# Attention output in parts of two banks with row statistics by part, and feed-forward rows transposed into two banks

### What does this kernel compute?

```python
q = x1 . Wq + bq;  k = Wk . x2 + bk;  v = Wv . x2 + bv      # x1, x2: 256 x 512 per core, q and k 32 wide
x = v @ softmax(q @ k, axis=2).T + x1                       # 256 tokens x 512
xa = ln(x); sx = shifted(xa) - xa
xxx = tanh((xa + sx*maa_x) @ maa_w1) @ maa_w2               # five mixes
xk, xw, xv, xr, xg = xa + sx*(maa_stack + xxx)
w = exp(-exp(time_decay + tanh(xw @ td_w1) @ td_w2)); r, k, v = xr@Wr.T, xk@Wk.T, xv@Wv.T; g = silu(xg@Wg.T)
out_t = r_t (u*k_t v_t + s);  s = k_t v_t + w_t*s           # scan over 256 tokens, 32 heads of 16
x1 = x + (group_norm(out) * g) @ Wo.T
xc = ln(x1); sx2 = shifted(xc) - xc
xk2 = xc + sx2*ffn_maa_k; xr2 = xc + sx2*ffn_maa_r
return x1 + sigmoid(xr2 @ Wfr.T) * (relu(xk2 @ Wfk.T)**2 @ Wfv.T)
```

### Which lines change?

The output of each half goes to two banks, cut at column group 3 for half 0 (384 and 128 columns) and at group 2 for half 1 (256 and 256). The residual and `bn_stats` run once for each part, and `bn_aggr` joins them. Half 1's output is four column groups instead of four matmuls of 512 columns: two ahead of half 0's transposes, one and a half behind them in place of four fill matmuls, and the last two matmuls between those of `front_w1_first`. The copies 1 and 3 of `exp_T` go from VectorE to ScalarE, the four sums over `Wv` follow each other on VectorE, and `first_state` moves behind the first part of half 1. At the other end `back_xcT(1)` writes slots 2 and 3 into bank 0 and signals after two transposes, and ScalarE's `back_xc(1)` waits for each pair.

```diff
--- before.py
+++ after.py
@@ -37,6 +37,7 @@
 EPS = 1e-5
 LAST_COLS = 160
 FILL = 128
+OUT_ENDS = ((3, 4), (2, 4))
 
 
 VECS = ["ln1_w", "ln1_b", "maa_x", "time_decay", "u", "gn_w", "gn_b", "ln2_w", "ln2_b", "ffn_k", "ffn_r"]
@@ -58,7 +59,7 @@
 AT = {use: i for i, use in enumerate(FRONT)}
 
 
-FILLS = {"load": 12, "shift": 4, "h": 2, "fk": 4}
+FILLS = {"load": 12, "h": 2, "fk": 4}
 
 _INS = ["wqk", "bqk", "ctx", "x", "wv", "consts", "heads", "state", "maa_w1", "maa_w2", "td_w1", "td_w2",
         "Wv", "Wk", "Wr", "Wg", "Wo", "Wfk", "Wfr", "Wfv"]
@@ -113,7 +114,7 @@
 
 
         xn = sb("xn", P, NH, E)
-        ln_stat, ln_mv, ln_var, ln_rstd = sb("ln_stat", P, NH, 6), sb("ln_mv", P, NH, 2), sb("ln_var", P, NH), sb("ln_rstd", P, NH)
+        ln_stat, ln_mv, ln_var, ln_rstd = sb("ln_stat", P, NH, 12), sb("ln_mv", P, NH, 2), sb("ln_var", P, NH), sb("ln_rstd", P, NH)
         xa, sx = sb("xa", P, SL, ROW), sb("sx", P, SL, TOK)
         h_a = sb("h_a", P, TOK)
         low_act = sb("low_act", DD + DM + 1, TOK)
@@ -156,11 +157,21 @@
         decay_bank = (bank[5], bank[1])
         var_of, rstd_of = xcT_bank[:, 0:T], xcT_bank[:, T:2 * T]
         fr_bank, fv_bank = (bank[0], xcT_bank), (bank[5], bank[1])
+
+        def xcT_of(h, s):
+            return bank[0] if h > 0 and s >= PAIR else xcT_bank
+
         fk_bank = (bank[2], bank[7], bank[3], bank[4])
         shift_bank = wo_bank
         FV_COLS = (slice(0, E - LAST_COLS), slice(E - LAST_COLS, E))
-        q_bank, k_bank, out_bank, value_bank = bank[0], bank[1], (bank[4], bank[5]), (bank[6], bank[7])
+        q_bank, k_bank, out_bank, value_bank = bank[0], bank[1], ((bank[4], bank[2]), (bank[5], bank[3])), (bank[6], bank[7])
         score_bank, attnT_bank = bank[2:6], bank[0:4]
+
+        def out_of(h, n):
+            return out_bank[h][n >= OUT_ENDS[h][0]][:, n * P:(n + 1) * P]
+
+        def out_part(h, q):
+            return slice(0 if q == 0 else OUT_ENDS[h][0] * P, OUT_ENDS[h][q] * P)
 
         def slots(ps):
             return ps[:, :].rearrange("p (s t) -> p s t", t=T)
@@ -393,21 +404,15 @@
                     last = nc.tensor.transpose(attnT_bank[n][:, m * P:(m + 1) * P], exp_n[:, n, m * P:(m + 1) * P], ident)
                 last.then_inc(attnT_filled, 1)
 
-            def attention_out(h, n):
+            def attention_out(h, n, ms=range(NT)):
 
                 pe.wait_ge(exp_ready, NT)
                 pe.wait_ge(vT_ready, 2)
                 pe.wait_ge(attnT_ready[n], 1)
-                for m in range(NT):
-                    last = mm(out_bank[h][:, n * P:(n + 1) * P], vT[:, m, toks(h)], exp_T[:, n, m * P:(m + 1) * P], start=(m == 0), stop=(m == NT - 1))
-                if n == NT - 1:
+                for m in ms:
+                    last = mm(out_of(h, n), vT[:, m, toks(h)], exp_T[:, n, m * P:(m + 1) * P], start=(m == 0), stop=(m == NT - 1))
+                if n + 1 in OUT_ENDS[h] and ms[-1] == NT - 1:
                     last.then_inc(attn_filled, 1)
-
-            def attention_out_wide(h):
-
-                for m in range(NT):
-                    last = mm(out_bank[h][:, :], vT[:, m, toks(h)], exp_T[:, :, m * P:(m + 1) * P], start=(m == 0), stop=(m == NT - 1))
-                last.then_inc(attn_filled, 1)
 
             def claim(h, use):
 
@@ -430,6 +435,8 @@
                 for s in range(SL):
                     pe.wait_ge(xx_ready, s + 1)
                     last = mm(ps[:, 0:T], maa_w1[:, s, 0:P], xx[:, s, :], start=(s == 0), stop=(s == SL - 1))
+                    if s < PAIR:
+                        attention_out(1, NT - 1, range(PAIR + s, PAIR + s + 1))
                 last.then_inc(front_filled, 1)
 
             def front_w1(h):
@@ -626,7 +633,7 @@
                     pe.wait_ge(xk2_ready, SL)
                     pe.wait_ge(xr2_scaled, SL)
                 pe.wait_ge(gate_ready, 1)
-                pe.wait_ge(x_mid_ready, h + 1)
+                pe.wait_ge(x_mid_ready, 2 * (h + 1))
                 mm(wo_bank[:, :], ident, x_res[:, h, :], start=True, stop=False)
 
             def back_wo(h):
@@ -638,9 +645,12 @@
 
             def back_xcT(h):
                 pe.wait_ge(xn2_ready, h + 1)
-                for s in range(SL):
-                    last = nc.tensor.transpose(slots(xcT_bank)[:, s, :], xn2[:, h, s * P:(s + 1) * P], ident)
-                last.then_inc(xcT_filled, 1)
+                if h > 0:
+                    pe.wait_ge(th_ffn_ready, 1)
+                for s in range(SL):
+                    last = nc.tensor.transpose(slots(xcT_of(h, s))[:, s, :], xn2[:, h, s * P:(s + 1) * P], ident)
+                    if s % PAIR == PAIR - 1:
+                        last.then_inc(xcT_filled, 1)
 
             def back_shift(h):
 
@@ -708,9 +718,11 @@
             attention_transpose(NT - 1)
             for n in range(1, NT):
                 attention_out(0, n)
-            attention_out_wide(1)
+            attention_out(1, 0)
+            attention_out(1, 1)
             front_xnT(0)
-            fill(FILLS["shift"])
+            attention_out(1, 2)
+            attention_out(1, 3, range(0, PAIR))
             front_w1_first()
             fill(FILLS["h"])
             mix(0, MIX_V, MIX_W, MIX_K, MIX_R)
@@ -787,13 +799,8 @@
                 invert(2)
                 attn_copy(0)
                 invert(3)
-                attn_copy(1)
-                value_sums(0)
-                value_sums(1)
-                attn_copy(3)
-                value_sums(2)
-                value_sums(3)
-                first_state()
+                for s in range(SL):
+                    value_sums(s)
 
             def key_weights():
 
@@ -806,11 +813,14 @@
                     dve.wait_ge(w_landed["Wv"], 16)
                 v.tensor_reduce(value_sum[:, s, :], w_proj["Wv"][:, s, :, :].rearrange("p o (g h) -> p h o g", h=H), AX_XY, ALU.add).then_inc(value_summed, 1)
 
+            def first_state_sum():
+
+                dve.wait_ge(w_state, 16)
+                v.tensor_reduce(state_sum[:, :], state0.rearrange("p (s j) -> p s j", j=D), AX_X, ALU.add).then_inc(state_summed, 1)
+
             def first_state():
 
-                dve.wait_ge(w_state, 16)
                 of = state0.rearrange("p (s j) -> p s j", j=D)
-                v.tensor_reduce(state_sum[:, :], of, AX_X, ALU.add).then_inc(state_summed, 1)
                 dve.wait_ge(state_summed, 1)
                 v.scalar_tensor_tensor(pairs[:, :, :, 0].rearrange("p (s c) r -> p s (c r)", s=SL), state_sum[:, :].unsqueeze(2).to_broadcast([P, SL, D]), -1.0 / D, of, ALU.mult, ALU.add)\
                     .then_inc(row0_ready, 1)
@@ -827,11 +837,14 @@
                 dve.wait_ge(attnT_filled, n + 1)
                 v.tensor_copy(exp_T[:, n, :], attnT_bank[n][:, :]).then_inc(attnT_ready[n], 1)
 
-            def attention_residual(h):
-
+            def attention_residual(h, q):
+
+                part = out_part(h, q)
                 dve.wait_ge(w_const, 16)
-                dve.wait_ge(attn_filled, h + 1)
-                v.scalar_tensor_tensor(x_res[:, h, :], out_bank[h][:, :], bv[:, h:h + 1], x_in[:, h, :], ALU.add, ALU.add).then_inc(x_mid_ready, 1)
+                dve.wait_ge(attn_filled, 2 * h + q + 1)
+                v.scalar_tensor_tensor(x_res[:, h, part], out_bank[h][q][:, part], bv[:, h:h + 1], x_in[:, h, part], ALU.add, ALU.add).then_inc(x_mid_ready, 1)
+                dve.wait_ge(x_mid_ready, 2 * h + q + 1)
+                v.bn_stats(ln_stat[:, h, q * 6:q * 6 + 6], x_res[:, h, part]).then_inc(stat_ready, 1)
 
             def normalise(dst, h, mean, inv_std, done):
 
@@ -839,9 +852,7 @@
                                 mean, inv_std, ALU.subtract, ALU.mult).then_inc(done, 1)
 
             def front_ln(h):
-                dve.wait_ge(x_mid_ready, h + 1)
-                v.bn_stats(ln_stat[:, h, :], x_res[:, h, :]).then_inc(stat_ready, 1)
-                dve.wait_ge(stat_ready, h + 1)
+                dve.wait_ge(stat_ready, 2 * (h + 1))
                 v.bn_aggr(ln_mv[:, h, :], ln_stat[:, h, :]).then_inc(mv_ready, 1)
                 if h == 0:
                     return
@@ -1122,11 +1133,15 @@
             dve.wait_ge(consts_set, CONSTS_SET)
             key_weights()
             attention()
-            attention_residual(0)
+            attention_residual(0, 0)
+            attention_residual(0, 1)
             front_ln(0)
+            first_state_sum()
             front_ln_apply(0)
-            attention_residual(1)
+            attention_residual(1, 0)
+            first_state()
             front_tokens(0)
+            attention_residual(1, 1)
             front_ln(1)
             mix_values()
             mix(0, MIX_W)
@@ -1395,11 +1410,13 @@
                     a(xr2[:, s, 1:T], slots(shift_bank)[:, s, 1:T], ACT.Copy, scale=ffn_vecs[:, 1, s:s + 1]).then_inc(xr2_scaled, 1)
 
             def back_xc(h):
-                act.wait_ge(xcT_filled, h + 1)
                 if h == 0:
+                    act.wait_ge(xcT_filled, SL // PAIR)
```

(8 more changed lines are left out.)

### Where does the old version spend its time?

The page is one execution under the profiler, slowest core; times in us unless marked ns, Lnnn a source line. Parts: engine busy times, 40 slices in busy tenths (PEclk is TensorE's granted clock), DMA queues, the critical chain, the costliest instruction groups (busy, mean ns, idle before and its releaser), DMA issues.

```text
span 131.7 us, 2399 instructions; the slowest of 8 cores (130.9 to 131.7 us)
## 1 busy us (share of the span) xinstructions
PE 121.4 (92%) x864; PEld 90.5 (69%) x864; DVE 98.3 (75%) x198; ACT 58.2 (44%) x144; POOL 62.4 (47%) x60
## 2 busy tenths in 40 slices
PE   6978989979998999999999899989799988989991
PEld 6834787558857989998794758935587353569460
DVE  2002899788989799999999999797899946359213
ACT  4010943476353961105250654593999144141410
POOL 0000539406000549999999999999991000100000
PEclk9999999999999999999999999999999999999999
DMA  1999999996044593035440000000000000000202
GB/s 37 169 303 298 276 356 325 312 341 274 12 83 81 167 316 162 0 63 107 75 80 2 0 0 5 0 2 0 0 5 0 0 0 0 0 0 5 80 0 80
DMA packets 7175, 13.22 MB, mean 100 GB/s; under 512 B 1051, under 2 KB 5147, under 8 KB 6140
## 3 DMA queue, kind: packets, MB, share of 16 engines
q1 hardware_dynamic: 7164, 13.07, 34.1%
HBM read 10.97 MB, written 0.52 MB: 87 GB/s over the span
## 4 chain that ended last, share of the span: by engine, by line
issue 37%; PE 20%; POOL 17%; DVE 11%; DMA 5%; ACT 5%; SPq 2%; POOLq 1%; DVEq 0%
POOL pairs L1552 9%; DMA wv<-in_wv 5%; POOL products_now L1545 4%; DVE shift_diff L807 3%; PE bank L673 3%; PE bank L468 3%; PE bank L620 3%; POOL vT L1545 2%; PE bank L698 2%; ACT vrep L1210 2%; SPq L303 2%; PE bank L487 2%; ACT xa L1239 1%; DVE exp_T L828 1%; DVE xn L838 1%
## 5 line engine op out<-in xcount | busy, mean ns | idle before, releaser
L990 DVE TENSOR_TENSOR_SCAN pairs<-bank,pairs 128x260 f32<-128x260 f32 x32 | 20.2, 679 | 0.2
L1003 DVE TENSOR_TENSOR states<-pairs,bank 128x2048 f32<-128x2048 f32 (+1 forms) x9 | 17.4, 1929 | 0.7 <-DVE pairs L990 0.4
L1545 POOL TENSOR_TENSOR products_now<-vrep,ctx_in 128x1024 f32<-128x1024 f32 x7 | 16.6, 2364 | 2.3 <-DVE pairs L973 1.9
L1545 POOL TENSOR_TENSOR vT<-vrep,ctx_in 128x1024 f32<-128x1024 f32 x7 | 16.8, 2400 | 0.7 <-POOL pairs L1552 0.7
L1575 POOL TENSOR_SCALAR vrep<-vrep,sum_inv 128x512 f32<-128x512 f32 x4 | 2.7, 693 | 14.4 <-DVE sum_inv L824 14.4
L354 PE MATMUL bank<-ones 128*128 128x128 f32 x44 | 8.3, 361 | 1.0 <-DVE pair_decay L1120 1.0
L354 PEld LDWEIGHTS bank<-ones 128*128 128x128 f32 x44 | 7.7, 268 | 1.5 <-DVE pair_decay L1120 1.0
L479 PEld LDWEIGHTS bank<-xm,Wg 128*128 128x128 f32 x64 | 7.4, 192 | 1.4 <-issue 1.4
L636 PE MATMUL bank<-Wo,exp_T 128*128 128x512 f32 x16 | 7.3, 602 | 1.0 <-DVE exp_T L1043 0.5
L479 PE MATMUL bank<-xm,Wg 128*128 128x128 f32 x64 | 7.5, 276 | 0.6 <-ACT pair_decay L1270 0.6
L1501 POOL TENSOR_TENSOR ln_rstd<-ln_var,half_neg 128x1 f32<-128x1 f32 x1 | 0.6, 557 | 15.6 <-DVE ln_var L1071 15.6
(11 more groups left out here) (202 smaller groups left out, 271.7 us busy)
## 6 DMA issues: line engine op xcount, KB each, us to landing
vrep<-v_sb SPq DMA_DIRECT2D x24, 64.0 KB, 2.1
Wv<-in_Wv SPq DMA_DIRECT2D x1, 1024.0 KB, 10.6
Wk<-in_Wk SPq DMA_DIRECT2D x1, 1024.0 KB, 12.6
Wr<-in_Wr SPq DMA_DIRECT2D x1, 1024.0 KB, 15.0
Wg<-in_Wg SPq DMA_DIRECT2D x1, 1024.0 KB, 17.2
Wo<-in_Wo SPq DMA_DIRECT2D x1, 1024.0 KB, 20.2
Wfk<-in_Wfk SPq DMA_DIRECT2D x1, 1024.0 KB, 21.9
Wfr<-in_Wfr SPq DMA_DIRECT2D x1, 1024.0 KB, 7.5
```

The source lines that it names most:

```text
L990: v.tensor_tensor_scan(st, w, st, 0.0, ALU.mult, ALU.add).then_inc(scanned, 1)
L1003: v.tensor_tensor(out, st, r_row, ALU.mult).then_inc(prod_ready, n)
L1545: g_.tensor_tensor(*kv_operands(h, c), ALU.mult).then_inc(pool_kv_ready, 1)
```

### How long did it take before?

| | |
|---|---|
| time, 3 runs | 133.24 us median (133.01 to 134.9) |
| the profiled execution's own time, and its span | 133.57 us, 131.7 us |
| spans of the cores | 130.9 to 131.7 us |
| TensorE matmul busy | 121.4 us, 92% |
| VectorE busy | 98.3 us, 75% |
| GpSimd busy | 62.4 us, 47% |
| ScalarE busy | 58.2 us, 44% |
| mean granted TensorE clock of the cores | 0.997 to 1.0 |

### What was expected?

The prediction took VectorE as the limit at the attention's end: 1.2 us won there plus 0.15 us at the other end make 1.35 us, so 133.24 becomes 131.9 us, range 131.2 to 132.8.

### Faster or slower?

Change in run time: -0.92%.

The changed kernel took 132.44 us in the median, the kernel before 133.56 us in the runs beside it, 20 of each; the ratio is 0.9908 (95% interval 0.9879 to 0.9937), within 2% as forecast. By this ratio it is 1.2 us less, and 0.8 to 1.6 us by the interval. All ratios here leave out executions in a slower state of the chip (three of the changed kernel's 20, which its median includes).

A forecast was written before the change was run, and what follows sets the result against it.

The forecast's parts named there:

- VectorE is the limit at the attention's end: At the attention's end PE has half 0's output at 21.65, but VectorE starts the residual only at 22.22 us.
- The statistics end 1.2 us earlier: Half 0's residual and statistics: the first part's end near 22.0, the second's near 22.5 us, 1.2 us earlier.
- So the 1.2 us survives: From half 0's statistics to the value mix: half 1's added work fits into waits, so the 1.2 us gain is kept.
- Half 1's later part fits into the idle time ahead of the value mix: Ahead of the value mix: half 1's second part with statistics adds some 0.2 us, where 0.43 us was idle.
- The scan starts and ends earlier by the same amount: Scan: PE, VectorE and GpSimd form one chain fed by the normalised rows, so it should move earlier by 1.2 us.
- The pairwise signal at the end is worth 0.15 us: At the other end: ScalarE's first slot comes about 0.3 us earlier, but PE waited only 0.18 us, so 0.15 us counted.
- The way to a slower kernel that was named: Half 1's statistics and value mix: smaller parts and ScalarE's longer list cause two waits of about 1 us each, giving 134.0 us.

### Why was the prediction right in its time, and which steps missed?

The forecast was 131.9 us with a range of 131.2 to 132.8, 1.35 us less than before. Measured were 132.44 us and a ratio of 0.9908 (0.9879 to 0.9937), 1.2 us less. The main cause is the one forecast: VectorE's list stood between the attention and the layer norm of half 0, and with the residual and statistics sooner the value projection behind them started 0.70 us earlier, of the 1.08 us that the kernel's end gained. With two copies and the first state moved off it, and with the statistics done in parts that begin when three of four column groups are there, the joined statistics were ready 0.98 us earlier (6.92 instead of 7.90 us after VectorE's first copy of `exp_T`). Both halves of that are needed. With the parts kept and the copies and the first state put back on VectorE, the statistics came 0.34 us later than before (8.24). With the moves kept and half 0's output in one part again, they came 0.33 us earlier (7.57), and the kernel with the parts ended a further 0.33 us ahead of that one (112.52 against 112.85).

- **VectorE is the limit at the attention's end: right.** The residual started 1.34 us earlier, at 4.88 us instead of 6.22 after the first copy, as the sum over durations had it (about 4.9). VectorE's sums were done at 4.60, and it then waited 0.28 us for PE's third column group, so with the change PE is the limit at this place.
- **The statistics end 1.2 us earlier: mis-sized, 0.98.** The parts have more fixed time than was counted: from the first part's residual to the end of the second part's statistics 1.6 us were forecast and 1.79 measured. Residual, statistics and joining take 2.04 us in parts (0.62, 0.56, 0.33, 0.29 and 0.21, partly overlapping) and 1.68 us in one piece.
- **"So the 1.2 us survives": the step that failed.** The normalisation right behind the statistics took 1.05 us instead of 0.72, and 0.33 us were lost there. Brought forward by 0.98 us, it now met GpSimd's last centring of `Wv`, whose end had come forward by only 0.60 (8.07 instead of 8.67 us after the first copy). When that one operation was put behind the normalisation, this took 0.72 us, and the last output operation ended 0.30 us earlier (112.22 instead of 112.52 us after the first copy). The prediction had looked at what each engine waits for, and not at what runs beside an operation on another engine.
- **Half 1's later part fits into the idle time ahead of the value mix: right.** The idle time fell from 0.43 to 0.15 us, and the projection started 0.70 us earlier where the transposes had started 0.65 earlier.
- **The scan starts and ends earlier by the same amount: missed by 0.16 us, to the good.** VectorE kept 0.70 us of lead through most of the scan, and had about 0.85 in its last part. GpSimd's products into `vT` took 2.36 us instead of 2.39. The cause is not in the schedule. The wider `ln_stat` moves every later buffer by 48 bytes; given to the kernel before without anything else, it brought 0.14 us at the end, and undone in the changed kernel it cost 0.17.
- **The pairwise signal at the end is worth 0.15 us: right in kind, 0.22 in size.** It was limited by PE, as forecast, which now goes from the Wfv to the Wfk matmuls without a gap. With one wait for all four transposes the stretch was 1.92 us again instead of 1.70.

So the sum was 0.98 - 0.33 + 0.05 + 0.16 + 0.22 = 1.08 us on every core, against 1.35 forecast. It is partly luck that the total came so close: the loss in the normalisation and the gain in the scan, neither of them foreseen, partly cancelled. The range, 0.4 to 2.0 us below the 133.24 us that the forecast started from, would have held without either. The way to a slower kernel that was named (ScalarE's longer list delays the value mix by more than was won) did not come about: GpSimd's centring, which needs ScalarE's means, ran through in 4.96 us as before and 0.60 us earlier.

The Trainium skill, in SBUF — State Buffer, section Who interferes with whom, says that VectorE and GpSimd share one pair of ports, that a `tensor_scalar` can take it when its operands meet the conditions of a two-port mode, and that whichever engine issues first has it for its whole instruction while the other is fully blocked. The trace agrees with a full block. The normalisation was longer by 0.33 us when it started 0.59 us ahead of the recorded end of GpSimd's operation, and by nothing when it started 0.20 us ahead of it (the kernel before) or behind it. On the eight cores of the changed kernel the overlap was 0.58 to 0.61 us, the normalisation took 1.04 to 1.07 us, and it ended 0.45 to 0.47 us behind the recorded end of the centring on each of them. That is the picture of a block that ends about 0.25 us ahead of the recorded end, and not of two engines sharing speed. Whether the normalisation ran in a two-port mode, and which port it used, no run here shows; alone it took 0.72 us, no less than `bn_stats` over as many columns (0.69).

### What carries over to other kernels?

When an operation is brought forward, look at what the other engines run in its new place, and not only at what it waits for: 0.33 of 0.98 us went to a GpSimd operation that was done 6 us before the value projection, the first to read its result, began, and one wait in GpSimd's list gave 0.30 back. Free the limiting engine first and split its work second, since each split costs fixed time (0.36 us here) and pays only where the engine would otherwise wait for data. Compare stages from a common mark inside the trace, core by core; it resolved 0.05 us where the time of the whole kernel had an interval of 0.8 us.

### What did the runs show of the hardware that was not expected?

- Where buffers lie changed the speed of GpSimd's multiplications: with every buffer behind `ln_stat` 48 bytes further on, a product of 128x1024 into `vT` took 2.36 us instead of 2.39 (median over the cores of the mean of seven, same code, same order), and the last output operation ended 0.14 us earlier. What it is in the addresses is open.
- With PE idle for 2.14 us ahead of half 0's transposes, four of eight cores were granted the lower level of 1.2 GHz for some 3 us shortly afterwards, and lost 0.7 us; the other four, with the same idle time, kept 2.4 GHz. This was one execution of the kernel with the copies and the first state back on VectorE, and that the idle time is the cause is not shown. In the profiled execution of the changed kernel PE was idle for 1.15 us at this place, and for 1.47 us in the kernel with the moves kept and half 0's output in one part, and no core of either lost its clock there.
- VectorE's normalisation from SBUF to SBUF was held by a GpSimd operation for 0.33 us, while other VectorE operations beside the same centring kept their lengths: before the change, half 0's residual and `bn_stats` took 0.74 and 0.69 us beside it, and half 1's took 0.75 and 0.69 us with GpSimd idle.
